# A graph attention layer: the first three windows gather rows of x and project them, and the head's transfers use another layout

### What is the reference?

```python
h = x @ Watt_w.T + Watt_b
e_raw = sum(h[dst] * tanh(h[src] + edge_attr), axis=-1)
e = leaky_relu(e_raw / 8)
alpha = exp(e - segment_max(e, dst)[dst]) / (segment_sum(...)[dst] + 1e-9)
h_neigh = segment_sum(x[src] * alpha, dst)
out = leaky_relu((x + h_neigh) @ W1.T + b1 + (x * h_neigh) @ W2.T + b2)
return layernorm(x + out)
```

### Which lines change?

- GpSimd issues the 45 gathers of windows 0 to 2 at the start of the program, from `x` and not from the table, into the x half of `got`. In 12 further steps of the head (`EARLY_STEPS`) TensorE transposes those rows and projects them, and VectorE writes h + bias into the h half of `got`. The engines' pipelines start behind these steps (`h_sb` at `HEAD_STEPS`).
- The index loads of windows 0 to 2 and three small loads move to ScalarE's queue, the loads of `x` move ahead of other loads on SyncE's queue, and the copies of x into `hx` move from GpSimd to ScalarE.
- `x`, `table` (and on the other path `state` and `out`) move with 97 consecutive nodes in one partition, where before node b * 128 + p was in partition p.
- `x_piece` and `xT` get memory of their own. The check of `dst` moves from the start of VectorE's list to behind head step 5.
- In the turn whose window `b` is the last one, ScalarE does `set_ids(b)` and `tanh(b, 3)` ahead of `copy_sum_prod` and `deviation`, and VectorE does `normalise_nodes(third)` behind `dot(b, 3)`. Two turns later, where `before` is the last window, VectorE does `neighbours(before)` ahead of `add_bias(third)`.

```diff
+FIRST = 3
+    EARLY_STEPS = [(w, c) for w in range(FIRST) for c in range(NC)]
+    HEAD_STEPS = len(STEPS) + len(EARLY_STEPS)
+    CHECK_STEP, FALLS_STEP, BRANCH_STEP = 5, 9, 10
...
-        xT = [edge[k][:, 0:STEP, :].rearrange("p g d -> p (g d)") for k in range(2)]
-        x_piece = [t[:, :, :].rearrange("p g c -> p (g c)")[:, 0:(BLOCKS - (PIECES - 1) * PIECE) * D]
-                   .rearrange("p (b d) -> p b d", d=D) for t in got]
+        xT = [sb(f"xT{k}", [P, STEP * D]) for k in range(2)]
+        x_piece = [sb(f"x_piece{k}", [P, PIECE if k < PIECES - 1 else BLOCKS - k * PIECE, D]) for k in range(PIECES)]
+
+        def by_partition(t):
+
+            return t[0:LAST * P, :].rearrange("(p b) d -> p b d", p=P)
...
-                sp.dma_start(x_piece[k][:, 0:z - a, :], x[a * P:z * P, :].rearrange("(b p) d -> p b d", p=P))\
-                    .then_inc(x_in[k], 16)
+                sp.dma_start(x_piece[k][:, 0:z - a, :], by_partition(x)[:, a:z, :]).then_inc(x_in[k], 16)
...
-                sp.dma_start(table[a * P:z * P, :].rearrange("(b p) d -> p b d", p=P), hx[:, a:z, :])\
+                sp.dma_start(by_partition(table)[:, a:z, :], hx[:, a:z, :])\
                     .then_inc(table_out, 16)
...
-            for k in range(PIECES):
-                place_x(k)
-            pool.wait_ge(x_set, PIECES)
+            for b in (at_block(0, n) for n in range(FIRST)):
+                pool.wait_ge(index_in[b.four], 32)
+                for c, tiles in enumerate(CHUNKS):
+                    for g in tiles:
+                        pool.indirect_dma_start(got[b.four][:, g, D:2 * D], None, x,
+                                                bass.IndirectOffsetOnAxis(ap=src_i[b.four][:, g:g + 1], axis=0))\
+                            .then_inc(gathered[b.four][c], 16)
             pool.wait_ge(consts, 5)
 
             def gather(third, before, prev, b, nxt, ahead):
-                if not exists(b):
+                if not exists(b) or not follows(b, FIRST):
                     return
...
+            def place_x(k):
+
+                act.wait_ge(x_in[k], 16 if k < PIECES - 1 else 32)
+                a, z = k * PIECE, (k + 1) * PIECE if k < PIECES - 1 else BLOCKS
+                act.activation(hx[:, a:z, D:2 * D], x_piece[k][:, :, :], ACT.Copy).then_inc(x_set, 1)
+
+            for s in range(HEAD_STEPS):
                 copy_xT(s)
+                if s % (PIECE // STEP) == 0 and s // (PIECE // STEP) < PIECES:
+                    place_x(s // (PIECE // STEP))
...
+                if final(b):
+                    set_ids(b)
+                    tanh(b, 3)
                 if exists(before):
                     copy_sum_prod(before)
                 if exists(prev) and carried(prev):
                     copy_carry(before)
                 if exists(third):
                     deviation(third)
-                if exists(b):
+                if exists(b) and not final(b):
                     tanh(b, 3)
                     set_ids(b)
...
+            def transpose_early(s):
+                w, c = EARLY_STEPS[s - len(STEPS)]
+                pe.wait_ge(gathered[w][c], 16 * len(CHUNKS[c]))
+                pe.wait_ge(xT_sb, s - 1)
+                for k, g in enumerate(CHUNKS[c]):
+                    last = pe.transpose(ps_hd[s % 2][0:D, k * P:(k + 1) * P], got[w][:, g, D:2 * D], ident[:, :])
+                last.then_inc(xT_ps, 1)
...
+                    for k in range(len(CHUNKS[EARLY_STEPS[s - len(STEPS)][1]])):
+                        last = pe.matmul(ps_sc[s % 2][:, k * D:(k + 1) * D], xT[s % 2][0:D, k * P:(k + 1) * P],
+                                         watt2T[0:D, 0:D], start=True, stop=True)
...
+            def step_early(s):
+
+                w, c = EARLY_STEPS[s - len(STEPS)]
+                a, z = cols(c)
+                dve.wait_ge(h_ps, s + 1)
+                dve.tensor_tensor(got[w][:, a:z, 0:D], ps_sc[s % 2][:, 0:(z - a) * D].rearrange("p (b d) -> p b d", d=D),
+                                  batt_bc[:, :].rearrange("p (a d) -> p a d", a=1).to_broadcast([P, z - a, D]),
+                                  ALU.add).then_inc(h_sb, 1)
...
             dve.wait_ge(iota_ps, 1)
...
+            dve.wait_ge(h_sb, HEAD_STEPS)
...
+                if final(before):
+                    dve.wait_ge(out_ps, third.n + 1)
+                    dve.wait_ge(xw_in[before.four], (before.fours + 1) * 16)
+                    neighbours(before, xw[before.four][:, :])
                 if exists(third):
                     add_bias(third)
...
-                if exists(before):
+                if exists(before) and not final(before):
                     dve.wait_ge(xw_in[before.four], (before.fours + 1) * 16)
                     neighbours(before, xw[before.four][:, :])
...
-                if exists(third):
+                if exists(third) and not final(b):
                     normalise_nodes(third)
                 if exists(b):
                     dot(b, 3)
                     set_gaps(b)
+                if exists(third) and final(b):
+                    normalise_nodes(third)
```

More of the change, by code:

```diff
@@ L69, in gnn_layer @@
     STEPS = [range(a, min(a + STEP, BLOCKS)) for a in range(0, BLOCKS, STEP)]
-    FALLS_STEP, BRANCH_STEP = 6, 7
+    EARLY_STEPS = [(w, c) for w in range(FIRST) for c in range(NC)]
+    HEAD_STEPS = len(STEPS) + len(EARLY_STEPS)
+    CHECK_STEP, FALLS_STEP, BRANCH_STEP = 5, 9, 10
     PIECE = STEP * (len(STEPS) // PIECES)
@@ L317, in gnn_layer @@
         g_in = edge_in[0], row_in[0], row_in[1]
-        g_got = gathered[0][0:3]
-        g_put = gathered[1][0]
+        g_got = gathered[3][0:3]
+        g_put = gathered[3][3]
         g_back = edge_in[1]
@@ L335, in gnn_layer, with head_shape @@
         block = ctx.enter_context(nc.Block())
+        def head_shape(s):
+            if s < len(STEPS):
+                return P, len(STEPS[s]) * D
+            return D, len(CHUNKS[EARLY_STEPS[s - len(STEPS)][1]]) * P
         def pipeline(e, step):
@@ L358, in edge_at, with final @@
             return E - W if b.known and b.n == FINAL else b.n * W
+        def final(b):
+            return b.known and b.n == FINAL
         def follows(b, n):
@@ L411, in _ @@
                 sp.dma_start(watt2[k * D:(k + 1) * D, k * D:(k + 1) * D], watt).then_inc(watt_in, 16)
[L412 to L416, removed]
+            for k in range(1, PIECES):
+                load_x(k)
+            sp.dma_start(x_piece[PIECES - 1][0:LAST_NODES, LAST - (PIECES - 1) * PIECE, :], x[LAST * P:N, :]).then_inc(x_in[PIECES - 1], 16)
             sp.dma_start(bases_i[:, 0:FINAL], dst[0:FINAL * W].rearrange("(a w c) -> a w c", a=1, c=W)[:, :, 0:1]
@@ L420, in _ @@
                 sp.dma_start(bases_i[:, k:k + 1], dst[e:e + 1].rearrange("(a e) -> a e", a=1)).then_inc(bases_in, 16)
-            for k in range(1, PIECES):
-                load_x(k)
-            sp.dma_start(x_piece[PIECES - 1][0:LAST_NODES, LAST - (PIECES - 1) * PIECE, :], x[LAST * P:N, :]).then_inc(x_in[PIECES - 1], 16)
             sp.dma_start(w12[:, 0, :], w1).then_inc(w12_in, 16)
@@ L434, in load_indices @@
                         .then_inc(index_in[b.four], 16)
-            for n in range(2):
-                load_indices(at_block(0, n))
             sp.wait_ge(old_set, 1)
@@ L515, in step @@
                     sp.wait_ge(h_left_set, ahead.n - 1)
-                    load_indices(ahead)
+                    if follows(ahead, FIRST):
+                        load_indices(ahead)
                     load_h(ahead, h_at)
@@ L534, in _ @@
                 for k in range(PIECES):
-                    a, z = k * PIECE, (k + 1) * PIECE if k < PIECES - 1 else BLOCKS
-                    sp.dma_start(state_piece[k][:, 0:z - a, :],
-                                 state[a * P:z * P, :].rearrange("(b p) d -> p b d", p=P)).then_inc(g_back, 16)
+                    a, z = k * PIECE, (k + 1) * PIECE if k < PIECES - 1 else LAST
+                    sp.dma_start(state_piece[k][:, 0:z - a, :], by_partition(state)[:, a:z, :]).then_inc(g_back, 16)
+                sp.dma_start(state_piece[PIECES - 1][:, LAST - (PIECES - 1) * PIECE, :], state[LAST * P:BLOCKS * P, :])\
+                    .then_inc(g_back, 16)
                 def store(a, z):
-                    sp.dma_start(out[a * P:z * P, :].rearrange("(b p) d -> p b d", p=P), hx[:, a:z, 0:D])\
+                    sp.dma_start(by_partition(out)[:, a:z, :], hx[:, a:z, 0:D])\
                         .then_inc(stored, 16)
@@ L619, in _ @@
                 pool.wait_ge(table_out, 16 * (len(STEPS) + 1))
-                pool.wait_ge(xT_ps, len(STEPS))
                 pool.memset(g_lower, 1.0).then_inc(g_lower_set, 1)
@@ L643, in _, with load_indices @@
         def _(act):
+            def load_indices(b):
+                o = edge_at(b)
+                for tile, vector in ((src_i[b.four], src), (dst_i[b.four], dst)):
```

(78 more changed lines are left out.)

### What does the profiler show before the change?

How to read it: one execution, slowest core, us unless ns; L and a number is a source line. 1 busy time by engine, 2 the same in 40 slices (tenths; PEclk the granted TensorE clock), 3 DMA queues, 4 the chain that set the end, 5 groups by cost and what they waited for, 6 DMA issues and landing times.

```text
span 2177.0 us, 45037 instructions
## 1 busy us (share of the span) xinstructions
PE 1521.4 (70%) x11357; PEld 1324.0 (61%) x11357; DVE 1282.1 (59%) x7377; ACT 1395.2 (64%) x3892; POOL 1590.2 (73%) x1678
## 2 busy tenths in 40 slices
PE   4377777777677777677777777777777777776775
PEld 4366666666566666666666666666666666665664
DVE  3455656666655556666655556666655566666654
ACT  1356666666666666666666666666666666666665
POOL 1777777777777777777777777777777777777773
PEclk7555555555555555555555555555555555555555
DMA  8333333333333233333333333333333333333331
GB/s 197 95 86 86 83 79 85 86 85 85 85 85 85 78 83 85 86 86 85 85 85 86 81 80 85 86 85 86 85 85 85 78 84 86 85 85 85 86 86 27
DMA packets 192127, 187.56 MB, mean 86 GB/s; under 512 B 138626, under 2 KB 151126, under 8 KB 192099
## 3 DMA queue, kind: packets, MB, share of 16 engines
q0 software_dynamic: 53280, 109.22, 19.2%
q1 hardware_dynamic: 138819, 78.02, 13.7%
HBM read 177.02 MB, written 10.07 MB: 86 GB/s over the span
## 4 chain that ended last, share of the span: by engine, by line
POOL 72%; issue 24%; PE 1%; DMA 1%; POOLq 1%; SPq 1%; DVE 1%; ACT 0%; DVEq 0%
POOL got L595 71%; PE ps_acc L900 1%; DMA weight<-in_dst 1%; SPq L445 0%; POOLq L593 0%; PE ps_spare L813 0%; PE ps_row L813 0%; PE ps_hd L802 0%; DMA table<-hx 0%; POOLq L344 0%; DMA got<-table,src_i 0%; SPq L411 0%; ACT weight L721 0%; DVE hotT L992 0%; DVE falls L994 0%
## 5 line engine op out<-in xcount | busy, mean ns | idle before, releaser
L595 POOL DMA_INDIRECT got<-table,src_i x1665 | 1583.2, 951 | 532.4 <-issue 507.2
L900 PE MATMUL ps_acc<-got,weight 128*128 128x65 f32 x3330 | 795.4, 423 | 296.0 <-ACT weight L721 164.1
L900 PEld LDWEIGHTS ps_acc<-got,weight 128*128 128x128 f32 x3330 | 735.4, 329 | 370.9 <-DVE sums L1169 313.7
L691 ACT ACTIVATE edge<-edge 128x256 f32<-128x256 f32 (+1 forms) x444 | 177.0, 399 | 568.7 <-DVE edge L1108 547.5
L721 ACT ACTIVATE weight<-hot,arg 128x128 f32<-128x128 bf16 x1665 | 506.4, 384 | 4.9 <-DVE arg L1156 4.9
L1119 DVE CUSTOM_DVE_ANT_0 edge<-edge,ps_hd 128x64 f32<-128x64 f32 x1665 | 268.5, 215 | 125.9 <-ACT edge L691 124.4
L842 PE MATMUL ps_hot<-ident,hot 128*128 128x128 bf16 x1665 | 209.9, 303 | 189.4 <-DVE hot L1097 188.6
L857 PEld LDWEIGHTS ps_hd<-h,hotT 128*128 128x128 bf16 x4995 | 315.0, 135 | 27.3 <-ACT hotT L674 6.6
L857 PE MATMUL ps_hd<-h,hotT 128*128 128x64 bf16 x4995 | 311.1, 243 | 10.4 <-DVE h L1088 10.4
L1108 DVE TENSOR_TENSOR edge<-edge,got 128x256 f32<-128x256 f32 (+1 forms) x444 | 182.2, 410 | 227.3 <-DMA got<-table,src_i 222.1
L842 PEld LDWEIGHTS ps_hot<-ident,hot 128*128 128x128 bf16 x1665 | 153.4, 137 | 226.2 <-DVE hot L1097 225.1
(11 more groups left out here) (117 smaller groups left out, 1390.9 us busy)
## 6 DMA issues: line engine op xcount, KB each, us to landing
edge<-in_edge_attr SPq DMA_DIRECT2D x111, 480.0 KB
got<-table,src_i POOLq DMA_INDIRECT x1665, 2.5
table<-hx SPq DMA_DIRECT2D x12, 512.0 KB
hw<-table SPq DMA_DIRECT2D x111, 32.0 KB
xw<-in_x SPq DMA_DIRECT2D x111, 32.0 KB
out<-y_out SPq DMA_DIRECT2D x111, 32.0 KB
got<-in_x SPq DMA_DIRECT2D x3, 768.0 KB, 12.0
src_i<-in_src SPq DMA_DIRECT2D x111, 7.5 KB
```

Source lines behind the costliest of these rows:

```text
L595: pool.indirect_dma_start(got[b.four][:, g, 0:2 * D], None, table, bass.IndirectOffsetOnAxis(ap=src_i[b.four][:, g:g + 1], axis=0))\
L691: act.activation(edge[b.two][:, a:z, :], edge[b.two][:, a:z, :], ACT.Tanh).then_inc(tanh_done[c], 1)
L900: last = pe.matmul(a_sum, weight[:, g, :], got[b.four][:, g, D:2 * D + 1], start=(g == 0), stop=(g == TILES - 1))
```

### How long did it take before?

| | before |
|---|---|
| median of 3 runs | 2180.35 us (2177.89 to 2180.82) |
| the profiled execution, its own time | 2178.77 us |
| its span in the trace | 2177.0 us |
| GpSimd (POOL) busy | 1590.2 us, 73% |
| TensorE (PE) busy | 1521.4 us, 70% |
| ScalarE (ACT) busy | 1395.2 us, 64% |
| VectorE (DVE) busy | 1282.1 us, 59% |
| GpSimd's gathers in the chain that ended last | 71% of the span |
| mean granted TensorE clock | 0.52 of full speed |

### What happened to the run time?

Run time went up by 0.59%.

| | before | after |
|---|---|---|
| median | 2179.65 us (8 runs, 2177.89 to 2180.97) | 2192.3 us (8 runs, 2191.53 to 2193.53) |
| the profiled execution's span | 2177.0 us | 2190.7 us |
| first gather | 54.2 us | 5.9 us |
| first gather of window 3 | 110.6 us | 87.2 us |
| last gather's start | 2143.6 us | 2143.0 us |

The kernel is 0.6% slower: ratio 1.0059, 95% interval 1.0048 to 1.007. GpSimd did get its head start. It lost it on the way, and the chain that ended last now runs through the other engines.

The account below looks back on a forecast made before the run. GpSimd's gathers, about 18.8 us a window, were taken to bound the kernel. From 2180.4 us, 36 us for the earlier window 4 and 2.5 us for the last turns were subtracted: 2142 us, between 2128 and 2158.

Parts of the forecast that it names:

- GpSimd's head start: At the kernel's start: 45 early gathers needing no table let window 4 start at 93 us, not 129.4: 36 us gained.
- The step that failed: From window 4 on: a 16 us turn of the other engines is shorter than 18.8 us of gathers; GpSimd sets the end.
- The way to the other side: If a turn without gather waits takes nearly 18.8 us, pipelines starting 19 us later set the end: about 2197 us; slower 0.04.
- Window 4's start: In the head: GpSimd waits some 10 us for window 0's sums, then starts window 4 at 93 us, not 129.4.
- The early gathers: At the start: 45 gathers from 7 us to about 64 us, so window 3 could start at 64 us, not 110.6.
- The first sums of window 0: In the head: estimated to end 25 us after the pipelines' start at about 68 us, so again about 93 us.
- The tail: In the last turns: new order removes most of a 1.8 us wait and 1.3 us of work before the last sums: 2.5 us.

### Why was the prediction wrong?

It forecast 2142 us, 38.5 us less than before: 36 us from GpSimd's head start and 2.5 us from the last turns. The result was 2192.3 us, 12.65 us more.

**The main cause: VectorE's loop was moved in its program, and at its new place it is fetched anew in each iteration.** The change puts 13 more instructions ahead of the loop. After that, VectorE stands still for 3.0 to 3.3 us, where before it was 0.5 us, at each of 25 jumps back. A set of four turns takes 76.3 us instead of the 73.8 us that it takes without the stall. With the loop moved on by 98 instructions that are never executed, and nothing else changed, the changed kernel took 2161.7 us beside 2184.3 us of the kernel before on the same chip: 1.0% faster, not 0.6% slower. Moved by 64, it kept the stall and took 2201.3 us. The unchanged kernel with 13 such instructions got the stall and took 2200.2 us. So on one chip a place with the stall costs the changed kernel 39.6 us against a place without it, and the rest of the change gains 22.6 us. No step of the prediction had a term for it; it looked at work, waits and transfers and never at where the code lies. That the place decides is shown; that three blocks of 128 instructions stay loaded and four do not is the theory that fits the six traces.

The Trainium skill has the mechanism (Runtime: NRT & Kernel Launch, Instruction fetch mechanics): fetching runs ahead in sequence, and a taken branch to code outside the window has to wait for a transfer. The stall of 3.0 us and the transfer that begins about 1 us after the jump agree with it. The page gives 32 KiB for most engines, held as two parts of 16 KiB. The transfers here were 8192 bytes each, and inside the loop they came one at a time, 121 to 134 instructions apart, so on the size of a step the measurement decides. Which of these places of the loop stall does not decide it, since steps of 16 KiB with suitable boundaries would single out the same ones.

**The step that failed: "a turn of the other engines, estimated at 16 us, is shorter than 18.8 us of gathers, so they catch up and GpSimd sets the end again".** The turn was mis-sized, and the stall was missing from it. Without gather waits and without the stall a turn measured 18.2 to 18.7 us, 18.4 us in the mean. That leaves 0.4 us a window against the gathers. The other engines would still catch up, but only at about window 50 and not within a few. With the stall the mean is 19.1 us, above the gathers' 18.8 us, and they never do. GpSimd, which had started window 3 23.4 us early, had to wait some 16 us in all for buffers, and its gathers took 4 ns longer each: the last one starts at 2143.0 us, where it was 2143.6 us before, and 47.7 us follow it instead of 33.4 us. A margin of 2% is gone with one wait of 2.5 us in 75.

**The way to the other side was named, but its number is near by luck.** The text said that if a turn takes nearly as long as a window's gathers, the pipelines' later start sets the end, at about 2197 us; it had a chance of 0.04. The backlog was indeed never made up, and the end is at 2192.3 us. But a turn of 18.4 us did not bring this about by itself: without the stall the kernel was faster. Nor did the later start make the sum. The pipelines started at 71.5 us instead of 48.8 us, yet VectorE's first scores came only 6.3 us later (83.1 us, not 76.8 us). From the first scores to the last it took 7.2 us more (2083.5 us, not 2076.3 us), and the 24 us behind them are the same.

**Window 4's start was put at 93 us and was 105.9 us.** This would have put the forecast out even without the stall. The early gathers ran as forecast (5.9 to 63.5 us, against 7 to 64). The first sums of window 0, forecast to end at about 93 us, ended at 95.4 us. What was missed is that window 3's indices are loaded by SyncE in its turn for window 1, at 84 us, so that window 3 began at 87.2 us and not at 64. With these loads moved to the start, window 3 began at 63.4 us, but window 4 then waited for its own indices until 103.3 us, and only 3.9 us came of it. Of the 36 us forecast 23.4 us reached window 4 (105.9 us, not 129.4 us), and 21.5 us in the run without the stall, where it began at 107.9 us. These and the shorter tail account for the 22.6 us that this run gained, to about 1 us.

**The tail was right.** 2.5 us were forecast. Without the stall 31.1 us lie behind the last gather's start, against 33.4 us before: 2.3 us, with the 1.77 us ahead of the last row transposes gone. The two traces are not from the same set of runs, and the new order was not run alone. The new layout of `x` and `table` was not run alone either, so what it adds within the head stays open.

### What carries over to other kernels?

Before a loop is blamed for slow work, look at what precedes its first instruction: a wait "for issue" of about the same length in each iteration, and a count of instruction transfers that grew with the iterations, were here the signs that the code is fetched again. The cure was cheap, since instructions in a path that is not executed move the loop. A change of a few instructions ahead of a loop should be compared at more than one place of the loop, or else the place is measured and not the change. When a bottleneck engine is given a head start, follow all that feeds it (here index loads issued by another engine's turn), and size the pace of the rest by following one whole turn, not by busy time.

### What did the runs show of the hardware?

- VectorE's code moved in transfers of 8192 bytes, inside the loop 121 to 134 instructions apart. At three places in its program a loop of 345 instructions had no transfers in its steady state; at three others it had five per iteration. With blocks of 128 instructions the first lie in three blocks and the others in four, once by only ten instructions.
- At the jump back VectorE then waited 3.0 to 3.4 us (3.6 us once) instead of 0.5 us, and that in the kernel before as in the changed one.
- Not all instruction transfers are of this size: a second queue (q8 on the page), with 10 to 12 transfers in a trace, all in the first 210 us or behind 2080 us, moved 16,384 bytes in each.
- Gathers of 128 rows of 256 bytes kept GpSimd as long as those of 512 bytes: 0.94 to 0.95 us each, but for two (1.1 and 2.5 us) of the 26 that began in the first 40 us, beside the head's traffic of 270 to 293 GB/s.
